# Two hardware loops written out as straight code, in a two-layer transformer and state-space kernel

**Trace summary.** How to read it: one execution, slowest core, us unless ns; L and a number is a source line. 1 busy time by engine, 2 the same in 40 slices (tenths; PEclk the granted TensorE clock), 3 DMA queues, 4 the chain that set the end, 5 groups by cost and what they waited for, 6 DMA issues and landing times. The chain is left out here.

```text
span 3107.7 us, 52027 instructions
## 1 busy us (share of the span) xinstructions
PE 2933.2 (94%) x16052; PEld 2356.7 (76%) x16052; DVE 1948.6 (63%) x3124; ACT 1610.8 (52%) x3107; POOL 1260.9 (41%) x975
## 2 busy tenths in 40 slices
PE   5999999999979869999999999999999999999698
PEld 5888888888768747777777777777777777777586
DVE  5666556665644237678667676766776676776441
ACT  3565556555622155565565565566556555655220
POOL 3334334432211234445445444444544454454211
PEclk9999999999989989999999999999999999999899
DMA  1000000000011011221121131122122111211111
GB/s 68 35 34 20 13 34 34 20 13 34 1 48 39 23 56 55 60 68 44 42 83 39 32 90 53 28 74 62 32 59 62 57 49 49 83 39 32 41 46 50
DMA packets 73147, 139.89 MB, mean 45 GB/s; under 512 B 13328, under 2 KB 14608, under 8 KB 71888
## 3 DMA queue, kind: packets, MB, share of 16 engines
q1 hardware_dynamic: 72912, 137.08, 14.5%
HBM read 134.16 MB, written 2.10 MB: 44 GB/s over the span
## 5 line engine op out<-in xcount | busy, mean ns | idle before, releaser
L1041 POOL TENSOR_TENSOR mx_w_lo<-mx_raw,mx_w_hi 128x512 fp32r<-128x512 f32 x291 | 378.9, 1305 | 467.0 <-ACT mx_w_hi L1129 467.0
L366 POOL TENSOR_TENSOR at_by_cos<-at_by_cos,at_by_sin 128x512 f32<-128x512 f32 x80 | 103.3, 1291 | 351.3 <-DVE at_by_sin L509 351.3
L91 PE MATMUL mx_O<-mx_o_hi,mx_u_lo 128*128 128x512 f32 x520 | 218.6, 420 | 12.7 <-POOL mx_u_lo L1031 12.7
L1031 POOL TENSOR_TENSOR mx_u_lo<-mx_u,mx_u_hi 128x512 fp32r<-128x512 f32 x130 | 170.7, 1320 | 97.4 <-ACT mx_u_hi L1121 97.2
L598 ACT ACTIVATE at_prob<-at_score,rope_rows 128x512 f32<-128x512 f32 (+3 forms) x256 | 131.4, 526 | 149.8 <-DVE rope_rows L528 149.8
L93 PE MATMUL mx_O<-mx_o_hi,mx_u_hi 128*128 128x512 f32 x520 | 204.3, 393 | 0.0
L92 PE MATMUL mx_O<-mx_o_lo,mx_u_hi 128*128 128x512 f32 x520 | 204.1, 393 | 0.0
L1595 DVE TENSOR_TENSOR mx_pairs<-mx_A,mx_cb 128x512 f32<-128x512 f32 x256 | 164.3, 683 | 59.4 <-ACT mx_A L1206 39.8
L1129 ACT ACTIVATE mx_w_hi<-mx_raw 128x512 fp32r<-128x512 f32 x291 | 178.1, 624 | 40.5 <-PE mx_A L93 21.9
L1560 DVE SCALAR_TENSOR_TENSOR mx_acc<-mx_A,mx_conv_s,mx_acc 128x511 f32<-128x511 f32 (+2 forms) x192 | 143.3, 747 | 84.4 <-ACT mx_acc L1160 79.9
L1068 POOL TENSOR_TENSOR mx_grown<-mx_grown,mx_skipT 128x512 f32<-128x512 f32 x96 | 120.4, 1275 | 156.1 <-DVE mx_grown L1603 156.1
(11 more groups left out here) (236 smaller groups left out, 8776.2 us busy)
## 6 DMA issues: line engine op xcount, KB each, us to landing
mx_raw<-in_w_mix SPq DMA_DIRECT2D x355, 256.0 KB, 2.6
rope_stage<-in_w_qkv SPq DMA_DIRECT2D x8, 1536.0 KB, 6.7
f_raw<-in_L_gu SPq DMA_DIRECT2D x20, 512.0 KB, 3.4
rope_stage<-in_w_o SPq DMA_DIRECT2D x8, 1024.0 KB, 5.3
f_d_raw<-in_L_d SPq DMA_DIRECT2D x20, 256.0 KB, 3.3
tables_signs<-mx_parts SPq DMA_DIRECT2D x192, 4.0 KB, 1.8
keep_resid<-in_x SPq DMA_DIRECT2D x1, 2048.0 KB, 8.3
out<-keep_resid SPq DMA_DIRECT2D x1, 2048.0 KB, 7.1
```

The costliest lines, as they stand in the source:

```text
L91: pe.matmul(out, w_lo, x_hi, start=first, stop=False, **kw)
L1031: pool.tensor_tensor(u_lo[:, m], u[:, m], u_hi[:, m].bitcast(F32), ALU.subtract)\
L1041: pool.tensor_tensor(w_lo[:, n % WS], raw[:, at], w_hi[:, n % WS].bitcast(F32), ALU.subtract)\
```

**Timings so far.**

| what | value |
|---|---|
| median of 3 runs | 3112.92 us (3111.08 to 3114.32) |
| profiled execution | 3109.45 us, span 3107.7 us, mean granted TensorE clock 0.980 |
| PE busy | 2933.2 us (94%), 16052 matmuls |
| DVE busy | 1948.6 us (63%) |
| ACT busy | 1610.8 us (52%) |
| POOL busy | 1260.9 us (41%) |
| DMA | 139.89 MB, mean 45 GB/s |
| instruction DMA | 108 packets, 1.77 MB and 127 packets, 1.04 MB |

**Computes.**

```python
def _L0_attn_ref(x, wq, wk, wv, wo):            # H, KV, HD = 32, 8, 128
    ...
    q = q * cos + _rotate_half(q) * sin
    k = k * cos + _rotate_half(k) * sin
    ...
    att = jax.nn.softmax(scores, axis=-1)
    out = jnp.einsum('bhts,bhsd->bhtd', att, v)
    ...
    return out @ wo

def _L1_attn_ref(...):                          # H, P, N, G, K = 128, 64, 128, 8, 4
    proj = input_states @ in_proj_w.T
    ...
    xBC = jax.nn.silu(jnp.moveaxis(conv, 1, 2) + conv_b)
    ...
    y = _ssd(hs, A, Bm, Cm, D, dt, dt_bias).reshape(b, l, INTER)
    g = y * jax.nn.silu(gate)
    gg = g.reshape(b, l, G, GS)
    var = jnp.mean(gg * gg, axis=-1, keepdims=True)
    g = (gg * jax.lax.rsqrt(var + EPS)).reshape(b, l, INTER) * norm_w
    return g @ out_w.T

x = x + _L0_attn_ref(_layernorm(x, axis=-1), ...)
x = x + _L0_ffn_ref(_layernorm(x, axis=-1), ...)
x = x + _L1_attn_ref(_layernorm(x, axis=-1), ...)
x = x + _L1_ffn_ref(_layernorm(x, axis=-1), ...)
```

**Change tried.** Both loops over registers become Python loops, which are written out when the program is built. The order of the work, the buffers and the semaphores stay; semaphore targets, weight rows and table columns become constants, and there are no branches back. Python's lists of turns (`turns`) and `Step` are as before.

```diff
@@ -330,7 +330,7 @@
         def steps(eng, step):
-            with eng.Fori(0, KV - 1) as kv:
+            for kv in range(KV - 1):
                 step(kv, turns(kv, body), False)
             step(KV - 1, turns(KV - 1, final), True)
 
@@ -921,10 +921,9 @@
                 eng.sem_inc(q[n], PER[n] if n in PER else PER_GROUP[n])
             if first_stage:
                 first_stage()
-            with eng.Fori(0, GROUPS // 2) as i:
-                for g in (2 * i, 2 * i + 1):
-                    for b in range(BATCH):
-                        body(Step(eng, g, b))
+            for g in range(GROUPS):
+                for b in range(BATCH):
+                    body(Step(eng, g, b))
             if last_stage:
                 last_stage(Step(eng, GROUPS, 0))
```

**Outcome.** Change in run time: -0.43%.

With both loops written out the kernel took 3098.55 us, median of five (3095.95 to 3099.7), against 3112.53 us (3111.08 to 3114.32): 14.0 us less, ratio 0.9957, 95% interval 0.9944 to 0.9969.

A forecast was written before the change was run, and what follows sets the result against it. The prediction took TensorE to set the pace where the change acts, with loop costs showing only at turns. It summed 3112.9 - 15 (mixer turns) - 1 (cheaper waits) = 3097 us, range 3084 to 3108 us.

The forecast's parts named there:

- The forecast of 15 us from three mixer turns: Mixer loop's three turns: straight code removes 9.8 us of TensorE idling and 5 us of slow clock, 15 us together.
- The clock term: After each mixer turn seven to eight matmuls stand 0.43 us apart, not 0.23: some 1.7 us a turn, 5 us in all.
- Register arithmetic is already hidden in the mixer: Mixer away from turns: TensorE is busy 99.26 of 100 us, so register arithmetic for the waits is already hidden.
- The attention's turns cost nothing because the sequencer had run ahead: Attention's seven turns: TensorE is busy 5.00 of 5.00 us through the turn, as its sequencer had run ahead.
- 0 to 3 us from cheaper waits in the attention: Attention's loop body: TensorE idles 4.03 us in 100 waiting for other engines; cheaper waits give only 0 to 3 us.
- The rival, stalls from fetching straight code: Both loops: fetching longer, new code stalls TensorE 1.5 us in each of 24 passes, giving 3133 us; slower had chance 0.07.

**Why the prediction was right, and where its reasons missed.**

**The main cause.** The gain is TensorE's own turn of the mixer's loop. Its body of four passes is too long to be kept, so at each of three turns the engine stopped 2.8 to 4.1 us for code: its branch took 3.5 to 4.7 us against 0.2 us in the attention. With TensorE's mixer program alone written out and everything else looped, the kernel took 3098.32 us (ratio 0.9955), as fast as the full change (3098.55); with the other four engines' programs written out instead, 3109.63 us (ratio 0.9993, 0.9983 to 1.0003). That it is the turn and not the register arithmetic was shown by turning the mixer's loop eight times over half the body, with the same arithmetic: 3128.47 us against 3112.06, ratio 1.0048 (1.0031 to 1.0065).

**The forecast of 15 us from three mixer turns** (9.8 us idle, 5 us slow clock behind) had the right mechanism and nearly the right size: the change gave 14.0 us, 9.6 to 17.4 by the interval. Turning eight times and not four made the kernel 16.4 us longer by the medians, 4.1 us a turn, which puts three turns at some 12 us; the one profiled execution of it, the longest of four, gives 5.0 us a turn. In profiled executions the mixer became 13.0 us shorter by TensorE's part, 3.5 by the other engines' and 17.5 by the whole change. The same code scattered by 3.6 us there (1750.0 to 1753.6 us), and the whole times, 3098.32 and 3098.55 us, show nothing beyond TensorE's part.

**The clock term** was right in kind and a little large. In the kernel before each stop at a mixer turn was followed by five to eight matmuls 0.43 us apart where 0.23 is usual, an estimated 1.4 to 1.6 us a turn from their starts, not 1.7; where the stop is gone the granted clock of the same 20 us is 1.00, not 0.91. This part of the price is in no wait row, and it isn't fixed: with only the four other engines written out one gap of 3.0 us had no slow matmul behind it, and with eight turns one of 3.0 us had some thirteen, an estimated 2.8 us.

**"Register arithmetic is already hidden in the mixer"** was nearly true, and the forecast put at nothing what it missed: away from the turns TensorE's busy time rose from 99.26 to 99.53 us per 100, and its waits for GpSimd's `mx_u_lo` fell from 12.7 us in 17 to 9.1 us in 9, 3.6 us. They fell to 9.8 us with TensorE's mixer program alone written out and to 10.4 us with the other four engines' alone. That register arithmetic made these waits was not shown by itself.

**"The attention's turns cost nothing because the sequencer had run ahead"**: the conclusion was right, the reason was not the one at work. The attention's body is short enough to be kept: TensorE's branch takes 0.2 us, and no instruction packet moved between 150 and 770 us, with six turns; the whole attention took 14 where straight code fetched 57. With two heads per turn the branch took 3.5 us there as well. Only in that run did the run-ahead matter, and it then hid most of the stall: TensorE was busy 10.00 of 10 us around the first turn, and the kernel took 3113.76 us, ratio 1.0006 (0.9997 to 1.0016). The Trainium skill, "Runtime: NRT & Kernel Launch", section "Instruction fetch mechanics", says that a taken branch whose target isn't in the current window of two pages, of 256 instructions each, forces a fetch ("Branching breaks sequential prefetch"), and gives TensorE room for 2048 instructions. The traces agree with the fetch and with the 2048: a pass of one head has 534 matmuls with as many weight loads, over 1,060 instructions, and turned freely; one of two heads, and two mixer passes with some 1,240 matmuls, did not. They don't agree with a window of two pages for TensorE, as the body that was kept is twice as long.

**"0 to 3 us from cheaper waits in the attention"**: an undisturbed pass went from 102.20 to 101.80 us. SyncE's loads of the output weights, two passes of the kernel before and then of the changed one:

```profile
319.13 0.56 SPq L342 DMA_DIRECT2D rope_stage<-in_w_o  x1
421.33 0.56 SPq L342 DMA_DIRECT2D rope_stage<-in_w_o  x1
```

```profile
321.33 0.55 SPq L342 DMA_DIRECT2D rope_stage<-in_w_o  x1
423.13 0.55 SPq L342 DMA_DIRECT2D rope_stage<-in_w_o  x1
```

That is 0.4 us times seven, inside the range, but less than what else varies. The six passes between the first and the last such load behind the entry took 614.7 us before and 614.1 after, as one more of them was a long one, and with the attention alone written out the kernel took 3113.35 us, ratio 1.0002 (0.9992 to 1.0011). Passes of 103.4 to 104.2 us, some 1.6 us or more too long, turned up once or twice in every profile, looped or not; in the one of the kernel before the granted clock is 0.83 from 210 to 220 us. Why they come was not tried.

**The rival, stalls from fetching straight code**, did not come true. Code that is only followed is fetched ahead of its use: in the straight mixer TensorE is busy 99.5 us or more of each 100 us between 1200 and 2800 us. What is fetched late is the target of a jump.

**What to carry to other kernels.**

Before writing out a loop, look at TensorE's branch in the sequencers' rows, and on the other engines at the time from the branch to the next instruction: 0.2 us means that the body is kept and there was nothing to gain here; 3.5 us means that every turn stops the sequencer. Whether the engine stops too is seen in its busy time around the turn. Where it does, fewer turns or straight code for the bottleneck engine alone give the gain. A shorter body makes it worse (3128.47 us with half of the mixer's) unless it becomes short enough to be kept; a mixer body of one pass, some 620 matmuls, was not tried. An unavoidable long branch is best placed where the engine has more than 3.5 us of work issued ahead, as behind the output projection's matmuls with two heads per turn. Don't take the named releaser of a gap at a turn for its cause when that engine finished long before.

**What the runs showed of the hardware.**

- A loop of 534 matmuls and their weight loads is executed from the engine's store: no instruction packet moved between 150 and 770 us, with six turns. At twice the length TensorE's taken branch costs 3.5 us instead of 0.2.
- Only TensorE shows this stop as a long branch. On the other engines the branch reads 0.04 to 0.07 us and the stop lies behind it: 2.9 us on VectorE and 3.3 us on GpSimd at a mixer turn, 0.3 us on GpSimd at an attention turn.
- The 3.5 us are the sequencer's. With matmuls issued ahead TensorE worked on without a gap. At the mixer's turn its branch began at 1564.1 us, 0.15 us after the start of the last sixteen small matmuls, which wait for a result just made: it idled 2.9 us, and its clock fell behind the gap, as behind all but one of those looked at.
